# Order of the additions, two more load buffers and one product in PSUM at the end of a fused two-layer kernel

**Profiler page.** The page is one execution under the profiler, slowest core; times in us unless marked ns, Lnnn a source line. Parts: engine busy times, 40 slices in busy tenths (PEclk is TensorE's granted clock), DMA queues, the critical chain, the costliest instruction groups (busy, mean ns, idle before and its releaser), DMA issues. The chain is left out here.

```text
span 757.9 us, 11478 instructions; the slowest of 8 cores (746.6 to 757.9 us)
## 1 busy us (share of the span) xinstructions
PE 569.7 (75%) x4584; PEld 538.7 (71%) x4584; DVE 575.4 (76%) x740; ACT 474.7 (63%) x506; POOL 303.8 (40%) x249
## 2 busy tenths in 40 slices
PE   7999999999999787787877897878879788600000
PEld 6999988888899787777777897867778777500000
DVE  0000169877786789999999899999999999998761
ACT  0000020000005899999999989999999999957650
POOL 2000001500005656767667367677576776110000
PEclk9888899999999999999999999999998999855555
DMA  8989003454301566768777677678687776679998
GB/s 245 286 252 274 6 1 121 157 167 153 125 0 49 133 127 138 170 136 172 162 142 170 135 157 149 139 149 175 136 176 144 146 147 109 183 233 326 322 328 313
DMA packets 46117, 126.12 MB, mean 166 GB/s; under 512 B 5200, under 2 KB 21616, under 8 KB 44016
## 3 DMA queue, kind: packets, MB, share of 16 engines
q0 software_dynamic: 12528, 45.62, 33.4%
q1 hardware_dynamic: 33536, 79.77, 32.4%
HBM read 48.31 MB, written 46.14 MB: 125 GB/s over the span
## 5 line engine op out<-in xcount | busy, mean ns | idle before, releaser
L588 PE MATMUL region<-band,t 128*128 128x128 f32 x2504 | 316.6, 284 | 77.2 <-POOL t L418 22.3
L588 PEld LDWEIGHTS region<-band,t 128*128 128x128 f32 x2504 | 300.0, 198 | 89.6 <-issue 41.1
L740 ACT ACTIVATE logs<-region 128x1024 f32<-128x1024 f32 x62 | 60.5, 1035 | 116.2 <-PE region L603 111.6
L542 PE MATMUL region<-logs 128*128 128x256 f32 x512 | 111.2, 379 | 0.0
L542 PEld LDWEIGHTS region<-logs 128*128 128x128 f32 x512 | 97.1, 190 | 13.1
L430 POOL TENSOR_TENSOR logs<-logs 128x1024 f32<-128x1024 f32 x32 | 65.6, 2051 | 32.5 <-DVE logs L1315 32.4
L492 PE MATMUL region<-big 128*64 128x193 f32 x256 | 72.8, 371 | 2.5 <-DMA big<-in_xw 2.5
L493 PE MATMUL region<-big 128*64 128x193 f32 x256 | 72.8, 371 | 0.0
L740 ACT ACTIVATE region<-region 128x1024 f32<-128x1024 f32 x62 | 64.2, 1036 | 12.4 <-PE region L588 12.2
L1160 DVE TENSOR_TENSOR logs<-logs 128x1024 f32<-128x1024 f32 x32 | 49.0, 1531 | 22.9 <-ACT logs L787 22.9
L436 POOL DMA_DIRECT2D logs<-logs x30 | 26.5, 883 | 81.3 <-ACT logs L752 81.3
(11 more groups left out here) (217 smaller groups left out, 1213.2 us busy)
## 6 DMA issues: line engine op xcount, KB each, us to landing
out<-big SPq DMA_DIRECT2D x60, 512.0 KB, 8.8
logs<-logs POOLq DMA_DIRECT2D x59, 512.0 KB, 4.8
logs<-in_xc SPq DMA_DIRECT2D x16, 1024.0 KB, 4.8
big<-in_xw SPq DMA_DIRECT2D x14, 1024.0 KB, 14.2
out<-logs POOLq DMA_DIRECT2D x28, 512.0 KB, 8.5
t<-out SPq DMA_DIRECT2D x20, 512.0 KB, 14.6
logs<-out SPq DMA_DIRECT2D x8, 512.0 KB, 16.6
big<-in_xw SPq DMA_DIRECT2D x3, 512.0 KB, 8.0
```

The costliest lines, as they stand in the source:

```text
L542: ins = t.matmul(by_row[:, :, r, :], xt[:, n % XT_RING, at + r, jh, :], weights[:, jh, :], start=(jh == 0), stop=(jh == 1))
L588: ins = t.matmul(dst[:, j * W:(j + 1) * W], part, band[:, k, :], start=(part is parts[0]), stop=(part is parts[-1]))
L740: a.activation(dst[:, :], src[:, :], ACT.Ln, bias=EPS, scale=scale).then_inc(logged[k], 1)
```

**Old kernel.**

- time, median of 3 runs (lowest to highest): 759.12 us (758.25 to 759.63)
- the profiled execution, its own time: 759.61 us
- its span, slowest core (core 0): 757.9 us
- spans of the 8 cores: 746.6 to 757.9 us
- busy share of the span: PE, DVE, ACT, POOL: 75%, 76%, 63%, 40%
- gate ready (end of the pass on L1214): 660.2 us
- last addition of a stored sum (L1282) begins: 742.57 us
- HBM read, written: 48.31 MB, 46.14 MB

**Reference program.**

```python
# layer 0
x = x + (gamma * attention_over_channels(gn(x)) + gn(x))
# layer 1, on v = gn(x)
v = (v - v.min()) / (v.max() - v.min() + EPS)
log_m = log(stack([box_sum(v, k) for k in (2, 4, 8, 16)]) + EPS)
alphas = einsum('bhwcs,s->bhwc', log_m, lr_c) / sum(lr_c ** 2)
squeeze = alphas.mean(axis=(1, 2))                     # needs every pixel
excite = sigmoid(relu(squeeze @ w1 + b1) @ w2 + b2)    # the gate
sim = (a * b).sum(-1) / (norm(a) * norm(b) + EPS)      # a, b from log_m, alphas
y = sim * sigmoid(alpha_norm) + (1.0 - sim) * v * excite
x = x + y
```

**Change tried.** Two further buffers take loads of stored sums: the first half of `t4`, and a new tensor `fixed` in which `ident`, `ones`, `group`, `maxs`, `mins` and `band` now lie together. `back` has 9 buffers for 7. The waits ahead of the first loads follow. The product held for unit 28 goes into the PSUM region `first` and not into half of `t4`. VectorE's and ScalarE's lists behind the gate are put in another order.

```diff
-        ident = sb("ident", [128, 128])
-        ones = sb("ones", [128, 128])
-        band = sb("band", [W, 4, W])
-        group = sb("group", [128, 128])
+        fixed = sb("fixed", [128, UNIT])
+        ident, ones, group = (fixed[:, 128 * k:128 * (k + 1)] for k in range(3))
+        maxs, mins = fixed[:, 384:384 + TILES], fixed[:, 448:448 + TILES]
+        band = fixed[:, 512:1024].rearrange("p (k w) -> p k w", k=4)
...
-                for ring, a in ((t2, 0), (t2, 1), (t8, 0), (t8, 1), (t4, 1))] + [third, quad[0]]
+                for ring, a in ((t2, 0), (t2, 1), (t8, 0), (t8, 1), (t4, 0), (t4, 1))] + [fixed[:, :], third, quad[0]]
...
-            sp.wait_ge(logged[0], UNITS)
+            sp.wait_ge(boxed[0], UNITS)
             sp.wait_ge(t4_ready, 2 * BLOCKS)
             for u in range(2):
                 load_back(u)
+            sp.wait_ge(boxed[1], UNITS)
             sp.wait_ge(boxed[3], UNITS)
             sp.wait_ge(boxed[2], UNITS)
-            for u in range(2, 5):
+            for u in range(2, 6):
                 load_back(u)
-            for u in range(LATE):
+            sp.wait_ge(turned, UNITS)
+            load_back(6)
+            for u in range(LOADED):
                 sp.wait_ge(added, u + 1)
                 sp.dma_start(out_unit[...], slot[:, u, :]).then_inc(out_stored, 16)
-                if u == 0:
+                if u == 4:
                     sp.wait_ge(curve_ready, UNITS)
-                    load_back(5)
-                if u == 2:
+                    load_back(7)
+                if u == 5:
                     sp.wait_ge(late_quad_free, 1)
-                    load_back(6)
+                    load_back(8)
...
# ScalarE
-            offset(z0)
             act.wait_ge(gate_arg, 1)
             a.activation(gate[:, 4:6], gate[:, 2:4], ACT.Exp).then_inc(gate_exp, 1)
-            square_linear(c0)
+            offset(z0)
...
-            gate_next(4)
+            gate_next(6)
+            square_linear(c0)
+            gate_next(2)
             invert(b0, 0)
-            gate_next()
+            gate_next(3)
             invert(b0, 1)
-            gate_next()
+            gate_next(3)
             invert(b0, 2)
...
             gate_next(LATE - gates.now())
+            for k in range(4):
+                invert(z0, k)
...
# VectorE
-            first_late = t4[:, 0:ROWS, :].rearrange("p r c -> p (r c)")
+            first_late = first[:, :]
...
-            held(a0, similar)
-            gate_argument()
             later_minus_earlier(z0)
             d21 = own.now()
+            gate_argument()
             gate_done()
...
             slope_pass(z0, d21)
+            add_next(2)
+            held(a0, similar)
+            add_next()
             late_linear(b0)
+            add_next()
+            late_square(b0)
             add_next()
             first_minus_third(z0)
             curve_pass(z0)
+            rest_pass(z0)
+            held_gated(a0)
             add_next()
             late_curve(c0, late_quad_free)
             add_next()
-            late_square(b0)
-            add_next()
-            rest_pass(z0)
-            add_next()
             late_linear(c0)
+            held_summed(a0)
             add_next()
             similarity(b0)
             similar = own.now()
-            add_next()
             product(b0, similar)
             add_next()
```

More of the change, by code:

```diff
@@ L54 @@
 LATE = UNITS - 4
-LATE_ORDER = (29, 28, 30, 31)
+LATE_ORDER = (28, 29, 30, 31)
+LOADED = LATE
 class Count:
@@ L140, in mk_conv_preact @@
         gate = sb("gate", [128, 8])
-        maxs = sb("maxs", [128, TILES])
-        mins = sb("mins", [128, TILES])
         slope = sb("slope", [128, UNITS])
@@ L292, in _ @@
                 load_back(u)
+            sp.wait_ge(boxed[1], UNITS)
             sp.wait_ge(boxed[3], UNITS)
             sp.wait_ge(boxed[2], UNITS)
-            for u in range(2, 5):
+            for u in range(2, 6):
                 load_back(u)
-            for u in range(LATE):
+            sp.wait_ge(turned, UNITS)
+            load_back(6)
+            for u in range(LOADED):
                 sp.wait_ge(added, u + 1)
                 sp.dma_start(out_unit[u // CHUNKS, u % CHUNKS], slot[:, u, :]).then_inc(out_stored, 16)
-                if u == 0:
+                if u == 4:
                     sp.wait_ge(curve_ready, UNITS)
-                    load_back(5)
-                if u == 2:
+                    load_back(7)
+                if u == 5:
                     sp.wait_ge(late_quad_free, 1)
-                    load_back(6)
-                if u + len(back) < LATE:
+                    load_back(8)
+                if u + len(back) < LOADED:
                     load_back(u + len(back))
@@ L312, in _ @@
                 sp.dma_start(out_unit[u // CHUNKS, u % CHUNKS], slot[:, u, :]).then_inc(late_stored, 16)
-            sp.wait_ge(out_stored, 16 * LATE)
+            sp.wait_ge(out_stored, 16 * LOADED)
             sp.wait_ge(late_stored, 16 * (UNITS - LATE))
@@ L860, in _ @@
             square_rest(z0)
-            gate_next(2)
+            gate_next()
+            square_linear(z0)
             invert(c0, 0)
@@ L867, in _ @@
             gate_next()
-            square_linear(z0)
             invert(c0, 3)
@@ L1216, in gate_done @@
                 done(d.tensor_scalar(cols(ACC), cols(NE), -1.0, 1.0, ALU.mult, ALU.add))
-            first_late = t4[:, 0:ROWS, :].rearrange("p r c -> p (r c)")
+            first_late = first[:, :]
             def held(y, made):
-                dve.wait_ge(boxed[2], UNITS - 1)
+                dve.wait_ge(ut_ready, UNITS)
                 dve.wait_ge(dve_done, made)
@@ L1430, in _ @@
             sum_late(z0)
-            add_next(LATE - adds.now())
+            add_next(LOADED - adds.now())
 POOL_CONST = 6 + 1 + 2 * len(SCALES) + 2
```

**Effect.** The edit hardly moved the run time (-0.42%).

The changed kernel took 755.36 us (median of 7 runs, 754.84 to 756.71) against 758.86 us before (median of 7). The ratio is 0.9958 with a 95% interval of 0.9946 to 0.997: 3.5 us by the medians, or about 3.2 us by the ratio. In part of the executions some pairs of cores run at a lower clock and longer, so the ratios leave these executions out, and the first four kernels of the experiments, where they were nearly all, are compared by the mean span of the cores in pairs above a clock of 0.905 (30 to 54 spans each, standard error 0.3 to 0.4 us).

The account below looks back on a forecast made before the run. The prediction took the DMA engines to bind the kernel behind the gate. About 5.5 us of idle transfer filled, less about 1 us lost, gave 759.1 - 4.5 = 754.6 us, 8 times in 10 between 751.5 and 758.4.

Parts of the forecast that it names:

- the 7.7 us of idle transfer time: Between 655 and 670 us, around the gate: DMA shares of 0.56, 0.45 and 0.45 leave 7.7 us that can be won.
- the prediction's own sum, filled less lost: Idle DMA time behind the gate: about 5.5 us filled, about 1 us lost again, a gain of 4.5 us.
- what is lost again: Passes collected behind the fifth addition delay the sixth to about 676 us; some additions then wait for loads: about 1 us.
- 5.5 us as filled: Of the 7.7 us of idle DMA time between 655 and 670 us, about 5.5 us can be filled.
- the passes of VectorE and ScalarE are ... not the limit later on: Behind the gate, both engines have as many passes as before and do not limit the kernel later; no size given.
- the two loads (3.3 us): Sixth and seventh loads go ahead of the gate, at about 656 and 657.5 us, filling 3.3 us of idle time.
- the five early additions: Two additions from about 661.5 us, then one behind each late pass: five stores and as many new loads by about 672.
- The slower way it named: Six gate multiplications first on ScalarE delay unit 29's inversion; VectorE stalls, the DMA queue runs dry: 761.5 us; slower 0.08.

Follow-up runs that it names:

- the first four kernels of the experiments: Changed kernel with its two added buffers undone (753.5 us), with VectorE's old order (742.7), with VectorE's stalls for ScalarE covered (740.5), and unchanged (742.1).

**Why the prediction was right, and where it missed.**

**Main cause.** The kernel is faster because two more load buffers let 512 KB loads run in transfer time that was idle around the gate, the factor that every unit waits for. With the buffers, the product of unit 28 in PSUM and looser waits ahead of the first loads added to the old order alone the time fell by 0.46% (ratio 0.9954, 0.994 to 0.9967), as much as with the whole change on the same chip (0.9952). With the gate made ready 0.8 us earlier alone it did not move (1.0005, 0.9996 to 1.0014). The new order of additions without the buffers made it 7.5 us slower. The looser waits were in both of the faster kernels and were not taken out alone; the idle time that they could fill, ahead of the last sums (the small sums over unit 31 from which the gate is made), fell by 0.2 us there, so their share looks small, but that is an argument and no test.

**What bounds the kernel: right.** The prediction said that behind the gate the DMA engines bind, that no byte goes away, and that only the 7.7 us of idle transfer time between 655 and 670 us can be won. The DMA share there went from 0.56, 0.45 and 0.45 to 0.94, 0.99 and 1.00.

**Time: right, with the gain a little too large.** 754.6 us was forecast, a gain of 4.5; 755.4 was measured, a gain of 3.5. That it came so near is in part luck. With the measured sizes the prediction's own sum, filled less lost, gives 4.8 - 3.0 = 1.8 us, or 2.5 us counted from the last sums, and not 3.5. The prediction had no term for the looser waits, and idle time ahead of the last sums fell by another 0.8 us with the whole change on the chip of the measured result (0.4 on the last chip).

**The term that was mis-sized: what is lost again.** The prediction took 5.5 us as filled and 1 us as lost. Measured as idle DMA time, the mean of the cores, 4.8 us were filled (5.5 counted from the last sums, as predicted) and 3.0 given back, three times the 1 us of the forecast, in a hole between 705 and 730 us that was not there before. With VectorE's two stalls for ScalarE covered by other work, the hole closed (0.4 us left) and the kernel became 1.6 us faster again (740.5 for 742.1 us, standard error 0.5).

**The step that failed: "the passes of VectorE and ScalarE are ... not the limit later on".** In the changed kernel VectorE waited 6.7 us in two stalls for ScalarE's inversions of units 30 and 31, and 6.3 us for two loads. The prediction had the loss at the sixth addition, delayed to about 676 us, and at waits for loads behind it. The sixth began at 673.4 without a wait; the eighth and ninth did wait for loads, but with the DMA engines at 1.00 and 0.99, so nothing was lost there yet. The loss came 25 us later, at the waits for ScalarE: the prediction counted passes and not dependences. What protects the DMA engines from a stall on VectorE is the work already issued. With the buffers alone VectorE stood still for up to 6.2 us, 8 to 10 transfers of 512 KB were still in hand, and the engines stayed at 0.99 and 1.01 in the windows of that stall. With the whole change the wait for loads had already run this stock down to 3, and 1.0 to 3.5 were left when ScalarE's inversions came.

**The credit was put in the wrong place.** The prediction counted both the two loads (3.3 us) and the five early additions towards the fill. The loads, with the looser waits, filled 3.0 us and earned the whole net gain. The early additions filled about 2 us more and cost 3.5 us later, and the time was the same with them and without (0.9952 and 0.9954). And they need the buffers: with seven, the sixth addition waited 8.6 us for a load that could not be issued before the curve pass of unit 31, and the seventh another 5.8.

**The slower way it named** was a VectorE stall behind six multiplications by the gate on ScalarE. Stalls for ScalarE did come, but at units 30 and 31 (2.7 and 4.0 us). At unit 29 VectorE stood 4.6 us for a load, and ScalarE's inversion was done by then.

**Open:** on the chip of the first runs about 3 us of idle time removed was worth 1.6 us; on the last chip the buffers removed 3.0 us of it, counted from the last sums, for 2.7 us less from there to the end, and the whole change removed 1.5 us net for 2.6 us less. The exchange is not one to one, and these runs don't say what sets it.

**What to carry to other kernels.**

In a tail that is bound by transfers, find the stretch in which the DMA engines idle and ask what keeps the next load from being issued: here it was a free buffer, and a dead tensor of constants served as one. Moving consumers earlier can drain the same stock of issued transfers that later carries the engines over a stall, so count idle transfer time over the whole tail, not where the change acts. And test the parts alone: here the buffers with their waits earned all, and the order without them cost 1%.

**What the runs showed of the hardware.**

The rate at full engines depends on the mix. In the changed kernel the windows of 660 to 705 us, with loads and stores in turn and a share of 0.99 to 1.03, moved 294 to 340 GB/s; at the end, where no addition starts after 736.8 us and only stores are left, they show

```profile
735.00:740.00 5.00, 0.00 (x0) 0.00 (x0) 2.97 (x3) 0.00 (x0) 0.00 (x0) 0.50 1.03 383
740.00:745.00 5.00, 0.00 (x0) 0.00 (x0) 0.00 (x0) 0.00 (x0) 0.00 (x0) 0.50 1.03 352
745.00:750.00 5.00, 0.00 (x0) 0.00 (x0) 0.00 (x0) 0.00 (x0) 0.00 (x0) 0.50 1.02 349
```

The Trainium skill, "HBM Reference", section Specifications (TRN2), says that two cores share one memory and get about 358 GB/s each when both stream; two of the three windows of stores lie near it (352 and 349), one above (383), and the mixed stretches lie below it.

A busy share of 1.0 is not a fixed rate either. For the same 31.1 MB, from 5 us ahead of the last sums to the end, the engines were busy 93.2 us in the kernel with the buffers alone, but 97.9 us on the first experiments' chip in a kernel that differs from it in ScalarE's order alone (mean of the cores of one execution each). So the busy time of the DMA engines is not set by the bytes alone, and filled idle time is not the size of a gain: here it was more than the gain in one comparison (3.0 for 1.6 us) and less in another (1.5 for 2.6 us).

A load does not land in the time of its own bytes. At about 320 GB/s 512 KB are 1.6 us, but the load that the sixth addition waited for with seven buffers took 10.9 us from issue to use. The Trainium skill, "DMA: Bandwidth & Descriptors", section Queues, rings and completion order, says that each DMA engine takes the descriptors of a queue in order; this run agrees so far as that nine transfers of the same queue were issued in the ten us before this load; it doesn't show their order in the engines.
